# Two-adapter groups: LoRA-A products in the spare 32 channels of the short block, which now comes first; A-down loaded in two halves

**Profiler page.** How to read it: one execution, slowest core, us unless ns; L and a number is a source line. 1 busy time by engine, 2 the same in 40 slices (tenths; PEclk the granted TensorE clock), 3 DMA queues, 4 the chain that set the end, 5 groups by cost and what they waited for, 6 DMA issues and landing times.

```text
span 1173.0 us, 26702 instructions
## 1 busy us (share of the span) xinstructions
PE 1130.7 (96%) x8252; PEld 1074.2 (92%) x8253; DVE 616.4 (53%) x1667; ACT 498.8 (43%) x1394; POOL 23.6 (2%) x20
## 2 busy tenths in 40 slices
PE   6999899589999999999999999999999999999997
PEld 6788678489999999999999999999999999999996
DVE  5464544545646464545464645555555555454542
ACT  3333112345535353535353544444544444444442
POOL 0000610000000000000000000000000000000000
PEclk9999999899999999999999999999999999999998
DMA  8431786542222222222323231313231323131310
GB/s 285 166 132 30 216 263 198 164 114 81 80 74 66 75 65 75 66 78 62 82 59 86 55 94 50 92 49 91 53 95 49 91 53 95 49 95 48 93 29 20
DMA packets 100170, 108.96 MB, mean 93 GB/s; under 512 B 18320, under 2 KB 71312, under 8 KB 99130
## 3 DMA queue, kind: packets, MB, share of 16 engines
q1 hardware_dynamic: 91946, 88.60, 27.6%
q10 hardware_dynamic: 6928, 12.76, 2.9%
q0 software_dynamic: 1152, 5.64, 1.7%
HBM read 86.04 MB, written 20.88 MB: 91 GB/s over the span
## 4 chain that ended last, share of the span: by engine, by line
PE 89%; SPq 5%; DMA 3%; issue 1%; DVE 1%; ACT 0%; ACTq 0%; DVEq 0%
PE bank L734 41%; PE bank L777 23%; PE bank L567 4%; PE bank L569 4%; PE bank L568 4%; PE bank L748 3%; PE bank L807 3%; DMA bdn<-in_b_down 1%; PE bank L716 1%; PE bank L715 1%; PE bank L690 1%; DMA xs<-in_x 1%; SPq L378 1%; PE bank L796 1%; SPq L402 1%
## 5 line engine op out<-in xcount | busy, mean ns | idle before, releaser
L1034 ACT ACTIVATE sg<-bank 128x256 f32<-128x256 f32 (+1 forms) x176 | 67.4, 383 | 369.9 <-PE bank L748 369.8
L1411 DVE TENSOR_TENSOR sg<-sg,bank 128x256 f32<-128x256 f32 (+1 forms) x176 | 73.8, 419 | 273.7 <-ACT sg L1034 273.6
L734 PE MATMUL bank<-xt_hi,wg_hi 128*128 128x256 f32 (+1 forms) x704 | 200.8, 285 | 0.0
L734 PE MATMUL bank<-xt_lo,wu_hi 128*128 128x256 f32 (+1 forms) x704 | 198.9, 282 | 0.0
L734 PE MATMUL bank<-xt_lo,wg_hi 128*128 128x256 f32 (+1 forms) x704 | 198.6, 282 | 0.0
L734 PE MATMUL bank<-xt_hi,wg_lo 128*128 128x256 f32 (+1 forms) x704 | 197.9, 281 | 0.0
L734 PE MATMUL bank<-xt_hi,wu_hi 128*128 128x256 f32 (+1 forms) x704 | 197.6, 281 | 0.0
L734 PE MATMUL bank<-xt_hi,wu_lo 128*128 128x256 f32 (+1 forms) x704 | 197.6, 281 | 0.0
L777 PE MATMUL bank<-w_hi,act_hi 128*128 128x274 f32 (+1 forms) x704 | 161.2, 310 | 0.4 <-ACT act_hi L839 0.4
L777 PE MATMUL bank<-w_lo,act_hi 128*128 128x274 f32 (+1 forms) x704 | 152.5, 298 | 0.0
L777 PE MATMUL bank<-w_hi,act_lo 128*128 128x274 f32 (+1 forms) x704 | 152.0, 297 | 0.0
(11 more groups left out here) (208 smaller groups left out, 1845.2 us busy)
## 6 DMA issues: line engine op xcount, KB each, us to landing
bst<-in_b_gu SPq DMA_DIRECT2D x128, 96.0 KB, 3.0
ad<-in_a_down SPq DMA_DIRECT2D x128, 88.0 KB, 2.0
bst<-in_b_gu SPq DMA_DIRECT2D x128, 76.0 KB, 2.6
xs<-in_x SPq DMA_DIRECT2D x136, 64.0 KB, 2.4
x_sorted<-x1o ACTq DMA_DIRECT2D x34, 256.0 KB, 2.6
agu<-in_a_gu SPq DMA_DIRECT2D x128, 64.0 KB, 1.9
xo<-x_sorted SPq DMA_DIRECT2D x128, 64.0 KB, 1.8
out<-xo SPq DMA_DIRECT2D x124, 64.0 KB, 1.6
```

The costliest lines, as they stand in the source:

```text
L734: pe.matmul(part, weights[k][:, c, cols], (xt_hi, xt_lo)[m][:, c, :], start=(c == 0 and n == 0 and part is parts[0]), stop=False, skip_gro ...
L1034: act.activation(sg[f % 2][0:FW[f], :], gu_bank[f % 2][0:FW[f], 0:GT], ACT.Silu).then_inc(silu_done, 1)
L1411: dve.tensor_tensor(s, s, gu_bank[f % 2][0:FW[f], GT:2 * GT], ALU.mult).then_inc(mul_done, 1)
```

**Timings so far.**

- time, median of 3 runs: 1178.18 us (1174.15 to 1178.74)
- profiled execution: its own time, its span: 1174.8 us, 1173.0 us
- TensorE busy: 1130.7 us, 96% of the span
- VectorE, ScalarE busy: 616.4 us (53%), 498.8 us (43%)
- mean granted TensorE clock: 0.986
- chain that ended last: TensorE 89%, SyncE's queue 5%, DMA 3%
- DMA, issue to landing: bst from b_gu (96 KB, 76 KB): 3.0 us, 2.6 us
- DMA, issue to landing: ad, agu, xo from x_sorted, out: 2.0, 1.9, 1.8, 1.6 us

**Reference program.**

```python
def reference(x, itok_B_3_7, itok_B_2_6, ...):

    def _L0_cond_ref(x, weight, adapter_ids):
        MAX_LORAS, OUT, IN = (8, 512, 512)
        B, S = (4, 256)
        w = weight[adapter_ids]
        return jnp.einsum('bsi,boi->bso', x, w)

    def _L0_ffn_ref(x, W_base, b_base, enc0, enc1, coefs0, coefs1, mask0, mask1):
        SCALING = 16.0 / 32.0

        def real_fourier_orthogonal_multiply(c):
            ...
        base = jnp.einsum('bsd,od->bso', x, W_base) + b_base
        e0 = jnp.einsum('bsd,rd->bsr', x, enc0)
        e1 = jnp.einsum('bsd,rd->bsr', x, enc1)
        w0 = coefs0 * mask0.astype(coefs0.dtype)
        w1 = coefs1 * mask1.astype(coefs1.dtype)
        decoded = jnp.einsum('bsr,eor->ebso', e0, w0) + jnp.einsum('bsr,eor->ebso', e1, w1)
        transformed = real_fourier_orthogonal_multiply(decoded)
        update = transformed.sum(axis=0)
        return base + update * SCALING

    def _L1_cond_ref(x, W_gate, W_up, W_down, A_gate, B_gate, A_up, B_up, A_down, B_down, lora_indices, layer_idx):
        B, N, H, F = (4, 64, 512, 1376)
        L, R, RANK = (1, 16, 16)
        SCALE = 0.5

        def lora_add(base, inp, A, B):
            Ab = A[layer_idx][lora_indices]
            Bb = B[layer_idx][lora_indices]
            t = jnp.einsum('bri,bni->bnr', Ab, inp)
            return base + jnp.einsum('bor,bnr->bno', Bb, t) * SCALE
        gate = lora_add(jnp.einsum('bnh,fh->bnf', x, W_gate), x, A_gate, B_gate)
        up = lora_add(jnp.einsum('bnh,fh->bnf', x, W_up), x, A_up, B_up)
        act = jax.nn.silu(gate) * up
        down = lora_add(jnp.einsum('bnf,hf->bnh', act, W_down), act, A_down, B_down)
        return down

    def _L1_ffn_ref(x, W, b, A, Bm, Wr):
        SCALE = 16.0 / 8.0
        base_out = jnp.einsum('bsi,oi->bso', x, W) + b
        gates = jax.nn.softmax(jnp.einsum('bsi,ei->bse', x, Wr), axis=-1)
        proj_r = jnp.einsum('bsi,eri->bser', x, A)
        lora_out = jnp.einsum('bser,eor->bseo', proj_r, Bm)
        lora_mix = jnp.einsum('bse,bseo->bso', gates * SCALE, lora_out)
        return base_out + lora_mix
    x = x + _L0_ffn_ref(_L0_cond_ref(x, L0_cond_weight, itok_B_3_7), ...)
    x = x + _L1_ffn_ref(_L1_cond_ref(x, ..., itok_B_2_6, 0), ...)
    return x
```

**Change tried.** The 96-channel block becomes the first of the 11 (weights and LoRA tables are laid out so). In the gate and up weight tables, which get 11 x 128 columns, columns 96 to 127 of that block hold for each group the A rows of its two adapters, hi and lo, written there by ScalarE and VectorE; the block's products then yield the LoRA-A result of a pair group in rows 96 to 127 of the same bank. Groups of more adapters still make their own LoRA-A products. The base products of blocks 0 and 1 of the next group move to where the LoRA-A products were and behind the second half of the down products of block 9, ahead of the LoRA-B products. The two tables for LoRA-B are made with one VectorE instruction (b_x) instead of two, and only 96 rows are used. The sums of a finished group are kept behind block 0 of the next one, and its mixing products come at blocks 2, 3, 5 and 6 instead of 0, 1, 4 and 5. A-down is loaded in two halves of blocks (0 to 5, 6 to 10), 8 issues each; the first is loaded for the next group, behind the b2 loads.

```diff
@@ -333,6 +343,15 @@
                 body(2 * it + 2, 0, it + 1, False, False)
             body(NG - 1, 1, NG // 2 - 1, False, True)
 
+        def spans(table, c):
+
+            return (table[:, c, 0:FW[0]], slice(0, FW[0])), (table[:, c, P:FX], slice(FW[0], F))
+
+        def tails(tables, agu):
+
+            rows = agu[:, :, :].rearrange("p b (c q r) -> p q c b r", c=KC, q=2)
+            return [(t[:, :, FW[0]:P].rearrange("p c (s r) -> p c s r", s=2), rows[:, q, :, 4:6, :]) for q, t in enumerate(tables)]
+
         def lora_cols(table, f, u):
 
...
@@ -394,12 +413,15 @@
                     rows = (j % SPT) * SEQ
                     sp.dma_start(out[seqs[j]], xo[par][rows:rows + SEQ, j // SPT, :]).then_inc(out_stored[par], 16)
 
-            def load_ad(g, loras):
-
-                wait(sp, ad_hi_ready, g * FB)
-                wait(sp, ad_lo_ready, g * FB)
+            def load_ad(g, loras, h):
+
+                if not isinstance(g, int) or g > 0:
+                    done = g * FB + (-FH[1] if h == 0 else 0)
+                    sp.wait_ge(ad_hi_ready, done)
+                    sp.wait_ge(ad_lo_ready, done)
+                f0, f1 = ((0, FH[0]), (FH[0], FB))[h]
                 for j in range(GB):
-                    sp.dma_start(ad[:, j, :, :], d["a_down"][loras[j]]).then_inc(ad_loaded, 16)
+                    sp.dma_start(ad[:, j, f0:f1, :], d["a_down"][loras[j]][:, f0:f1, :]).then_inc(ad_loaded[h], 16)
 
             def load_b2(g, loras):
                 wait(sp, mix_done, 2 * g)
@@ -410,12 +432,14 @@
             def load_group(g, par, turn, last):
 
                 loras = of_group(g, lora_regs, lora_slot, NC2)
-                load_ad(g, loras)
+                load_ad(g, loras, 1)
                 load_b(g, of_group(g, slot_regs, lora_slot, NC2), 1)
                 if not last:
                     slots = of_group(g + 1, slot_regs, lora_slot, NC2)
                     load_agu(g + 1, slots)
                 load_b2(g, loras)
+                if not last:
+                    load_ad(g + 1, slots, 0)
                 store_out(g - 1, 1 - par)
                 if not last:
...
@@ -525,7 +549,9 @@
             load_w2(0)
             load_w2(1)
             load_b(0, slots, 1)
-            load_ad(0, of_group(0, lora_regs, lora_slot, NC2))
+            loras = of_group(0, lora_regs, lora_slot, NC2)
+            for h in range(2):
+                load_ad(0, loras, h)
             sp.wait_ge(stage_lo, ST_W)
...
@@ -536,7 +562,8 @@
                     load_b(1, slots, 0)
                 load_w2(f)
             loras = of_group(1, lora_regs, lora_slot, NC2)
-            load_ad(1, loras)
+            for h in range(2):
+                load_ad(1, loras, h)
             sp.wait_ge(stage_lo, ST_N)
...
@@ -547,6 +574,7 @@
             slots = of_group(2, slot_regs, lora_slot, NC2)
             load_agu(2, slots)
             load_b2(1, of_group(1, lora_regs, lora_slot, NC2))
+            load_ad(2, slots, 0)
             store_out(0, 0)
             load_x1(2, 0, 1)
...
@@ -699,57 +727,63 @@
                 with pe.Else():
                     do(False)
 
-            def lora_a(g):
-                pe.wait_ge(xt_hi_ready, 2 * (g + 1))
-                pe.wait_ge(xt_lo_ready, 2 * (g + 1))
-                pe.wait_ge(agu_mixed, g + 1)
-                pe.wait_ge(agu_lo_ready, g + 1)
-                by_kind(g, lora_a_of)
-
-            def lora_a_of(pair):
-                for q in range(2):
-                    dst = m_bank[0][:, q * GT:(q + 1) * GT]
-                    for c in range(KC):
-                        lhs = [x[:, c * 2 + q, :, :].rearrange("p b r -> p (b r)") for x in (agu_hi, agu_lo)]
-                        if pair:
-                            pe.matmul(dst, lhs[0], xt_hi[:, c, :], start=(c == 0), stop=False)
-                            last = pe.matmul(dst, lhs[0], xt_lo[:, c, :], start=False, stop=(c == KC - 1))
-                        else:
-                            last = three(dst, lhs, (xt_hi[:, c, :], xt_lo[:, c, :]), c == 0, c == KC - 1)
-                last.then_inc(lora_a_done, 1)
-
-            def gate_up(g, f, first):
-                w, cols = FW[f], slice(f * P, f * P + FW[f])
-                dst = gu_bank[f % 2]
-                if first and f == 0:
-                    pe.wait_ge(stage_hi, ST_W)
-                    pe.wait_ge(stage_lo, ST_W)
-                if f != 1:
-                    wait(pe, mul_done, g * FB + (f - 1 if f else 0))
-                parts = [dst[0:w, q * GT:(q + 1) * GT] for q in range(2)]
-
-                for part, weights in zip(parts, ((wg_hi, wg_lo), (wu_hi, wu_lo))):
-                    for c in range(KC):
-                        for n, (k, m) in enumerate(((0, 0), (0, 1), (1, 0))):
-                            pe.matmul(part, weights[k][:, c, cols], (xt_hi, xt_lo)[m][:, c, :],
-                                      start=(c == 0 and n == 0 and part is parts[0]), stop=False, skip_group_check=True)
+            def base(g, f, first):
+
+                n, cols = g * FB + f, slice(f * P, (f + 1) * P)
+                wait(pe, mul_done, n - 1)
+                if f == 0:
+                    if first:
+                        pe.wait_ge(stage_hi, ST_W)
+                        pe.wait_ge(stage_lo, ST_W)
+                    pe.wait_ge(xt_hi_ready, 2 * (g + 1))
+                    pe.wait_ge(xt_lo_ready, 2 * (g + 1))
+                    pe.wait_ge(tail_hi_ready, g + 1)
+                    pe.wait_ge(tail_lo_ready, g + 1)
+                dst = gu_bank[(g + f) % 2]
+                terms = [(w, c, k, m, q) for q, w in enumerate(((wg_hi, wg_lo), (wu_hi, wu_lo))) for c in range(KC)
+                         for k, m in ((0, 0), (0, 1), (1, 0))]
+
+                def term(at):
+                    w, c, k, m, q = terms[at]
+                    return pe.matmul(dst[:, q * GT:(q + 1) * GT], w[k][:, c, cols], (xt_hi, xt_lo)[m][:, c, :],
+                                     start=(at == 0), stop=False, skip_group_check=True)
+
+                for at in range(len(terms) - 1):
+                    term(at)
+                if f > 0:
+                    term(-1)
+                    return
+
+                def last_and_lora_a(pair):
+                    last = term(-1)
+                    if not pair:
+                        for q in range(2):
+                            for c in range(KC):
+                                lhs = [x[:, c * 2 + q, :, :].rearrange("p b r -> p (b r)") for x in (agu_hi, agu_lo)]
+                                last = three(m_bank[0][:, q * GT:(q + 1) * GT], lhs, (xt_hi[:, c, :], xt_lo[:, c, :]), c == 0, c == KC - 1)
+                    last.then_inc(lora_a_done, 1)
+
+                by_kind(g, last_and_lora_a)
+
+            def lora_b(g, f):
+                dst, k = gu_bank[(g + f) % 2], (g + f) % 2
                 pe.wait_ge(b_hi_ready, g * FB + f + 1)
-                pe.wait_ge(b_lo_ready, g * FB + f + 1)
+                pe.wait_ge(b_x_ready, g * FB + f + 1)
                 if f == 0:
                     pe.wait_ge(t_hi_ready, g + 1)
-                    pe.wait_ge(t_mix_ready, g + 1)
+                    pe.wait_ge(t_rows_ready, g + 1)
                     pe.wait_ge(t_lo_ready, g + 1)
 
-                def lora_b(pair):
-                    k = f % 2
-                    terms = ((b_mix[k], t_mix),) if pair else ((b_hi[k], t_hi), (b_hi[k], t_lo), (b_lo[k], t_hi))
+                def add(pair):
+                    terms = ((b_x[k], t_x),) if pair else ((b_hi[k], t_hi), (b_hi[k], t_x), (b_x[k], t_hi))
+                    rows = 3 * TAIL if pair else P
                     for q in range(2):
                         for n, (b, t) in enumerate(terms):
-                            last = pe.matmul(parts[q], b[:, q, 0:w], t[:, q, :], start=False,
+                            last = pe.matmul(dst[0:FW[f], q * GT:(q + 1) * GT], b[0:rows, q, 0:FW[f]], t[0:rows, q, :], start=False,
                                              stop=(q == 1 and n == len(terms) - 1), skip_group_check=True)
                     last.then_inc(gu_done, 1)
 
-                by_kind(g, lora_b)
+                by_kind(g, add)
 
             def down(g, f, first, tiles=(0, 1)):
...
+            lora_b(0, 1)
 
 
             for g in range(NG):
                 first, last = g == 0, g == NG - 1
-                for f in range(FB):
-                    gate_up(g, f, first)
-                    if not first:
-                        post(g - 1, f)
-                    if f >= 2:
-                        if f == FB - 1 and not last:
-                            transpose_x1(g + 1, (g + 1) % 2, (g + 1) // 2)
-                        down(g, f - 2, first)
+                for f in range(2, FB):
+                    base(g, f, first)
+                    lora_b(g, f)
+                    if not first and f in PE_POST:
+                        post(g - 1, PE_POST[f])
+                    if f == FB - 1 and not last:
```

(225 more changed lines are left out.)

80 lines of the change are left out of this document (34 added, 46 removed).

**Estimate beforehand.** TensorE was taken as the bound. Per group -1.9 +1.9 +1.2 = +1.2 us, 17 us for 14 groups; with groups 0 and 1, +17 to +18; a third off gave +12: 1190 us, range 1158 to 1202.

**Effect.** Run time went up by 4.7%.

The changed kernel takes 1233.38 us (median of 4 runs, 1226.13 to 1235.46) against 1178.34 us for the kernel before: ratio 1.047, 95% interval 1.0446 to 1.0495. The profiled execution has a span of 1232.1 us, 59.1 us more than before.

What follows compares the result with a forecast made beforehand.

Steps and rivals of the forecast that it cites:

- The removed products: Sixteen LoRA-A products of each two-adapter group leave TensorE's path: 1.9 us a group, 28.5 us over 15 groups.
- The prediction's way to the other side: SyncE's queue chain is shorter than summed, no transpose waits, B comes in time: about 1154 us; faster given 0.22.
- The wait ahead of the transposes: TensorE waits for the next x1 before each group's transposes: 8.9 us taken from 7.0 spare, about 1.9 us.
- the chain from the first b2 issue to x1: In SyncE's queue, eight A-down issues between the b2 loads and the store add some 4.2 us.
- the transposes are due 4.5 us sooner: Mix products move from block 5 to 6, so x1's chain starts one step later: 4.67 us.
- The spare time: Before the change, x1 lands at 688.0 and the transposes need it at 695.05: 7.0 us spare.
- The second wait, B and the LoRA-A result: B after x1 delays the LoRA-A result's split to about 11 us after the transposes, due at 9.75: about 1.2 us.
- a third off its 17 us: Forecast loss over all groups cut by a third, as both waits are differences of long chains: to +12 us.
- Group 0: Eight more issues ahead of its w2 pieces in SyncE's queue hold TensorE up by some 4 us; nothing won.

**Why the prediction was wrong: the queue's order was seen, its weight was not.**

**The main cause.** The kernel became 4.7% slower (1233.38 against 1178.34 us) because two moves that the removed products do not need made the next group's x1 and B late. Eight more DMA issues (A-down's first half) stand in SyncE's queue between the loads for the mixing products (b2) and the store, and the mixing products, which free the buffer of b2 and so start that chain, come one block later. With both undone and the folded LoRA-A products kept, the kernel took 1156.7 us (ratio 0.983), and a group 56.10 us instead of 61.44. With one of them undone it took 1168.3 or 1167.1 us, so either alone costs 10 to 12 us and the two together 77. Put into the kernel before, without any folded product, the two made 1255.4 us of 1177 us. The folding is worth about 20 us.

**The removed products, forecast at 1.9 us a group, 28.5 us in all.** They are gone (256 products less), but a group with nothing in its way takes 56.10 us against 57.43: 1.33 us. The rest lies in the products that stay. By the distances of their starts (means of 12 groups, that kernel against the one before) the down products take 0.23 us more in a group, the transposes of the sums 0.19, LoRA-B 0.09 and the base products 0.07; why, no run settled. The prediction's way to the other side, 1154 us if nothing waits, came close to the 1156.7 us of that run, but not by its own sum: a group saved less than forecast, and group 1 took 3.2 us less, since its wait of 2.1 us for b2 is gone.

**The wait ahead of the transposes, forecast at 1.9 us.** This is the step that failed most. The wait was there in each of 14 groups, but 2.9 us long on average (40.3 us; 1.73 to 4.00). What the change adds was sized well: the chain from the first b2 issue to x1 grew by 4.4 us (forecast 4.2), and the transposes are due 4.5 us sooner behind that issue, 18.7 us instead of 23.1 (forecast 4.7). What was wrong is the chain of before, which the prediction read in one group. At 16.0 us that group has the shortest chain of the 14; their mean is 17.1 us and the longest 17.9. The spare time was 6.0 us on average, 5.2 to 7.1, and not 7.0. About half of the difference is the gap between the store's issues and x1's, which holds the wait for the store to land: 1.5 us in the group that was read, but 2.8 to 3.5 us in five of the 14. In the kernel before, one group earlier:

```profile
614.48 3.91 SPq L408 DMA_DIRECT2D b<-b_dram  x8
619.54 3.85 SPq L395 DMA_DIRECT2D out<-xo  x8
626.40 4.33 SPq L386 DMA_DIRECT2D xo<-x_sorted  x8
```

(The chains end at the start of the last x1 issue plus the median landing of 1.8 us.) After the change the chain takes 21.5 us, 20.4 to 22.6, and 21.5 less 18.7 are the wait that was measured.

**The second wait, B and the LoRA-A result, forecast at 1.2 us a group.** From the transposes to the LoRA-B products it took 11.6 us on average, where it takes 9.9 with nothing in the way (the run with both undone); so this cost 1.7 us. The path was right: in one group the LoRA-A result was complete 10.9 us behind the start of the transposes (675.5), where about 11 was forecast. TensorE's waits there sum to only 6.8 us, because in most groups it was late itself, with a low clock behind the wait for x1.

**What was left out: the clock.** Behind a wait of 3.67 us TensorE's granted clock was 1.00 (2.4 GHz) for 1 us, 0.50 (1.2 GHz) from 666.1 to 669.1 us and then 1.00 again, after products without a gap; in the 4.7 us behind the wait 25 products were made instead of 38. So it was in 10 of the 14 groups. The Trainium skill, "TensorE: Matmul & The Clock Gate", section "What's actually happening", says that the throttled clock is the default and that activity releases it; the trace agrees. It was no term to add on top of late B, though, but ran beside it. In the four groups whose clock stayed at 1.00 there, the transposes were followed by LoRA-B after 11.4 to 11.8 us, and in nine of the ten with the low clock after 11.4 to 11.6. With the wait filled by 20 products of no use the clock stayed at 1.00 in 13 of 14 groups, and the time was 1240.6 us, no less, because LoRA-B then waited for B. The two waits, the slow stretch and the 1.33 us won belong to one loop, whose length the queue sets: in one group 34.0 us from mix to LoRA-B, then 27.6 us of TensorE's own work, 61.6 us.

**The size.** In all +12 us was forecast and +55 measured; for a group +1.2 and +4.0. The 2.8 us between are 1.0 in the wait for x1, 0.5 in the wait for the LoRA-A result, 0.6 less saved, and 0.7 in the rest of the group, which was put at nothing. Of these 0.7 us, 0.4 are three groups whose clock was low behind LoRA-B instead; 0.3 stay open. The prediction also took a third off its 17 us, because the waits are differences of long chains. That cut went the wrong way: a chain that is longer than read adds its full length to 14 groups.

**Group 0, forecast at 4 us lost.** From the first transposes to those of group 1 it took 66.1 us instead of 62.3: 3.8 us. This step held, and for the reason given, the w2 pieces that come later through the queue: ScalarE's longest wait for one is 10.5 us instead of 5.9, and 10.4 us in the kernel before with A-down's halves alone.

**Small pieces were not the cause.** A-down now comes in rows of 384 and 320 bytes, and packets under 512 B rose from 18320 to 53648. The Trainium skill, "DMA: Bandwidth & Descriptors", section "Specifications", asks for at least 512 B for full rate. No run here measures that rate. The run at 1156.7 us has all of these pieces: what hurt was where they stand in the queue, not their size.

**What to carry to other kernels.**

Before loads or their triggers are moved in an in-order DMA queue, follow the loop that closes over it: from the event that frees the buffers, through all issues and landings, to the last operand that the bound engine needs (here B, not x1), and compare the whole loop with that engine's own work in it. Read the loop in every round that the trace holds and not in one: here the round that was read had the most to spare of 14. As soon as the loop is the longer of the two, each microsecond put into the queue is paid in every round, and a warmer clock won nothing here (1240.6 against 1233.4 us). A prefetch whose consumer is far away goes behind the loads whose consumer is near.

**What the runs showed of the hardware beyond that.**

The granted clock behind waits of the same length differed. Two waits for x1 of 2.48 us each were followed by 4.7 us at 1.00 in one group and at 0.64 in another; behind 2.13 us it was 1.00, behind 2.20 us 0.64. In three of the four groups where it stayed at 1.00 behind the wait for x1, it fell behind the next wait, 1.3 to 1.8 us ahead of LoRA-B (0.57 to 0.62 in the next 4 us). Eight issues for b2, A-down, x1 or the store held SyncE's queue for 3.9 to 5.4 us in the groups of the changed kernel, whether they moved 34, 48 or 64 KB each. So a transfer cut in two costs the queue twice: A-down whole (88 KB) held it for 4.0 to 5.5 us in a group, and in halves for 4.0 to 5.4 us two times.
